# Attention values in four 32-column tiles, row sums over tile pairs added on GpSimd

### What does this kernel compute?

```python
x = x + gnn(layernorm(x), adj, Wq, Wk)          # 3327 tokens, 128 features
h = rmsnorm(layernorm(x), ln1_w)                # the attention block
q = rope(h @ wq.T)      # 4 heads of 32
k = rope(h @ wk.T)      # 2 key/value heads of 32, each for two query heads
v = h @ wv.T
att = softmax(causal(q @ k.T / sqrt(32)))       # over 3327 tokens
y = att @ v
u = layernorm(x) + y @ wo.T
flat = rmsnorm(u, ln2_w)                        # then: router, top 2 of 8 experts,
...                                             # each silu(flat @ w1.T) * (flat @ w3.T) @ w2.T
```

### Which lines change?

`V` loses its column of ones and its padding, and each of the four heads gets a product of its own, into 32 partitions of the same PSUM bank (columns 0 to 255). The row sums are separate products with a 32-column matrix of ones, into columns 256 to 511 of that bank. For tiles before the diagonal, POOL first adds two neighbouring `E` tiles in place, so that one sum product serves two tiles; the two diagonal tiles are summed alone. `E` gets seven buffers in place of four. At a block's end DVE takes the reciprocal of the sums and multiplies, one 128-row product per half block goes through `wo`, and DVE adds the result to `U` from PSUM. ACT makes the rows of `U` during the attention, where DVE made them in the projection. The preparation of expert weights starts at tile 20 in place of 8, POOL's other work is spread along the tiles, and one moment computation is moved ahead of the last graph tile.

```diff
-VM = 64
-VG = HD + 1
-EBUF = 4
+EBUF = 7
...
+        def summed_at(i, p):
+            return min(2 * p + 4, slots(i) - 1)
...
         def stats_slot(i):
-            return min(8, slots(i) - 1)
+            return min(4, slots(i) - 1)
...
-        WEIGHTS_FROM = 8
+        WEIGHTS_FROM = 20
... (POOL)
-            def attention_out(b):
-                pool.wait_ge(zr_ready, b + 1)
-                for g in range(NKV):
-                    pool.tensor_tensor(Z[:, g, :, :, 0:C], Z[:, g, :, :, 0:C], <reciprocals>, ALU.mult)
-                for g in range(NKV):
-                    for h in range(2):
-                        pool.tensor_tensor(U[:, 2 * b:2 * b + 2, :], U[:, 2 * b:2 * b + 2, :], Z[:, g, :, h, 0:C],
-                                           ALU.add).then_inc(out_step, 1)
+            def pair_sum(i, p):
+                n = tile_number(i, 2 * p)
+                pool.wait_ge(e_ready, n + 2)
+                pool.wait_ge(pv_done, n + 1)
+                both, more = E[n % EBUF], E[(n + 1) % EBUF]
+                if p == 0:
+                    both = both.rearrange("p (a q) -> p a q", q=BT)[:, :, P:BT]
+                    more = more[:, 0:2 * BT].rearrange("p (a q) -> p a q", q=P)
+                pool.tensor_tensor(both, both, more, ALU.add).then_inc(e_paired, 1)
...
+            for i in range(NB):
+                for k in range(slots(i)):
+                    if k % 2 == 1 and k < 2 * i:
+                        pair_sum(i, k // 2)
+                    n = tile_number(i, k)
+                    if weight_of(n):
+                        low_half(n)
+                    routing_along(n)
... (ACT, in exp_tile)
-                wait(act, pv_done, n + 1 - EBUF)
+                if n >= EBUF:
+                    act.wait_ge(e_summed, sum_of_tile(n - EBUF) + 1)
...
+            def u_rows(i):
+                act.wait_ge(u_ready, 1 if i < LAST else 2)
+                for t in range(2 * i, 2 * i + 2):
+                    act.activation(U[:, t, :], X1[:, t, :], ACT.Identity, scale=stat[:, 3, t:t + 1],
+                                   bias=stat[:, 6, t:t + 1]).then_inc(u_done, 1)
... (DVE)
+            def normal_values(b):
+                dve.wait_ge(ot_ready, b + 1)
+                link(dve.reciprocal(OT[:, BT:2 * BT], OT[:, BT:2 * BT]))
+                dve.tensor_tensor(OT[:, 0:BT], OT[:, 0:BT], OT[:, BT:2 * BT], ALU.mult).then_inc(ot_normal, 1)
+
+            def add_output(b):
+                dve.wait_ge(z_ready, b + 1)
+                dve.wait_ge(u_done, 2 * (b + 1))
+                dve.tensor_tensor(U[:, 2 * b:2 * b + 2, :], U[:, 2 * b:2 * b + 2, :],
+                                  score_banks(out_number(b))[:, 0, 0:2 * C].rearrange("p (t c) -> p t c", t=2),
+                                  ALU.add).then_inc(out_step, 1)
... (PE, in values)
-                for g in range(NKV):
-                    dst = ps[VM * g:VM * g + VM, 6, :].rearrange("p (h q) -> p h q", h=2)
-                    src = E[n % EBUF][:, g * 512:(g + 1) * 512].rearrange("p (h q) -> p h q", h=2)
-                    ...
-                    ins = pe.matmul(dst, V[:, 2 * j + u, g, :], src, start=k == 0, stop=k == slots(i) - 1,
+                q0 = P if k == 1 else 0
+                for h in range(NH):
+                    w = BT - q0
+                    ins = pe.matmul(ps[HD * h:HD * h + HD, 6, q0:BT], V[:, 2 * j + u, h // 2, :],
+                                    E[n % EBUF][:, h * w:(h + 1) * w], start=k == 0, stop=k == slots(i) - 1,
                                     skip_group_check=True)
...
+            def sums(i, k):
+                n = tile_number(i, k)
+                if k < 2 * i:
+                    pe.wait_ge(e_paired, i * (i - 1) // 2 + k // 2 + 1)
+                q0 = P if k == 1 else 0
+                for h in range(NH):
+                    w = BT - q0
+                    ins = pe.matmul(ps[HD * h:HD * h + HD, 6, BT + q0:2 * BT], ones[:, 0:HD],
+                                    E[n % EBUF][:, h * w:(h + 1) * w], start=False, stop=k == slots(i) - 1,
+                                    skip_group_check=True)
+                ins.then_inc(e_summed, 1)
+
+            def through_wo(b):
+                pe.wait_ge(ot_normal, b + 1)
+                r = out_number(b)
+                pair_free(r)
+                for t in range(2):
+                    ins = pe.matmul(score_banks(r)[:, 0, t * C:(t + 1) * C], OT[:, t * P:(t + 1) * P], Wo,
+                                    start=True, stop=True)
...
                     values(i, k)
+                    for p in range(i):
+                        if summed_at(i, p) == k:
+                            sums(i, 2 * p)
+                    if k >= 2 * i:
+                        sums(i, k)
+                    if i > 0 and k == 2:
+                        through_wo(i - 1)
                     next_scores(i, k)
-                    if i > 0 and k < 2:
-                        through_wo(i - 1, k)
```

More of the change, by code:

```diff
@@ L107, in graph_ffn_program @@
         Ks = sb("Ks", [P, NKV, TP], F16)
-        V = sb("V", [P, NT, NKV, VM], F32)
+        V = sb("V", [P, NT, NKV, HD], F32)
+        E_last = sb("E_last", [P, 1024], F32)
         adj2 = adj_bytes[:, :].rearrange("p (s t c) -> p s t c", s=2, t=NT)
@@ L137, in graph_ffn_program @@
         Wr = cut(NE)
-        WoA = cut(2 * (C + 1)).rearrange("p (h c) -> p h c", h=2)
+        Wo = cut(C)
         ln1 = cut(1)
@@ L182, in graph_ffn_program @@
         H16 = Qs[:, :, :, :].rearrange("p b h t -> p (b h t)")[:, 0:NT * HW16].rearrange("p (t c) -> p t c", t=NT)
-        E = [tmp[:, 1024 * k:1024 * k + 1024] for k in range(EBUF)]
         h_bytes = H1[:, :, :].rearrange("p t c -> p (t c)")
-        Z = h_bytes[:, 2048:2048 + 8 * (C + 1)].rearrange("p (g t h c) -> p g t h c", g=NKV, t=2, h=2)
+        E = ([tmp[:, 1024 * k:1024 * k + 1024] for k in range(4)]
+             + [h_bytes[:, 1280 + 1024 * k:2304 + 1024 * k] for k in range(2)] + [E_last[:, :]])
         sl = [tmp[:, 768 * k:768 * k + 768] for k in range(2)]
@@ L196, in graph_ffn_program @@
         m8 = sb("m8", [P, 2, NH], F32)
-        zr = sb("zr", [P, NKV, 2, 2], F32)
         LG = sb("LG", [P, NT, NE], F32)
@@ L227, in graph_ffn_program @@
         dve_step = sem("dve_step")
-        zr_ready, z_scaled, out_step = sem("zr_ready"), sem("z_scaled"), sem("out_step")
+        e_paired, e_summed, ot_normal, out_step = map(sem, ("e_paired", "e_summed", "ot_normal", "out_step"))
         act_step = sem("act_step")
@@ L243, in graph_ffn_program @@
         x_kept, share_step, blend_step = sem("x_kept"), sem("share_step"), sem("blend_step")
-        stats_done, u_done = sem("stats_done"), sem("u_done")
+        stats_done, u_ready, u_done = sem("stats_done"), sem("u_ready"), sem("u_done")
         proj_done, v_done, rope_parts, rope_sum, qh_done, ql_done = map(sem, (
@@ L247, in graph_ffn_program @@
         a_ready, m_ready, negm_done = map(sem, ("a_ready", "m_ready", "negm_done"))
-        rows_read, z_ready, z_read = sem("rows_read"), sem("z_ready"), sem("z_read")
+        rows_read, z_ready = sem("rows_read"), sem("z_ready")
         s_ready, e_ready, pv_done, ot_ready = map(sem, ("s_ready", "e_ready", "pv_done", "ot_ready"))
@@ L311, in pair_number, with out_number, sums_up_to, sum_number @@
         def pair_number(i, k):
-            return tile_number(i, k) + 2 * max(0, i - 1) + (min(k - 2, 2) if i > 0 and k > 2 else 0)
-        def out_number(b, t):
-            return pair_number(b + 1, 2 + t) + 1 if b + 1 < NB else tile_number(NB, 0) + 2 * LAST + t
+            return tile_number(i, k) + max(0, i - 1) + (1 if i > 0 and k > 3 else 0)
+        def out_number(b):
+            return pair_number(b + 1, 3) + 1 if b + 1 < NB else tile_number(NB, 0) + LAST
+        def summed_at(i, p):
+            return min(2 * p + 4, slots(i) - 1)
+        def sums_up_to(i):
+            return i * (i + 3) // 2
+        def sum_number(i, k):
+            return sums_up_to(i) + (k // 2 if k < 2 * i else i + k - 2 * i)
+        def sum_of_tile(n):
+            i = next(i for i in range(NB) if n < tile_number(i + 1, 0))
+            return sum_number(i, n - tile_number(i, 0))
         def score_banks(r):
             return ps[:, 2 + r % 2 * 2:4 + r % 2 * 2, :]
-        def out_slot(i):
-            return min(5, slots(i) - 1)
         def stats_slot(i):
-            return min(8, slots(i) - 1)
+            return min(4, slots(i) - 1)
         LAST = NB - 1
         AHEAD = 3
-        WEIGHTS_FROM = 8
+        WEIGHTS_FROM = 20
         def group_start(g):
@@ L540, in _, with low_half @@
                     rope_add(i)
-            def attention_out(b):
-                pool.wait_ge(zr_ready, b + 1)
-                for g in range(NKV):
-                    pool.tensor_tensor(Z[:, g, :, :, 0:C], Z[:, g, :, :, 0:C],
-                                       zr[:, g, :, :].unsqueeze(3).to_broadcast([P, 2, 2, C]),
-                                       ALU.mult).then_inc(z_scaled, 1)
```

(140 more changed lines are left out.)

2 lines of the change are left out of this document (removed).

### What did one profiled run look like?

The page is one execution under the profiler, slowest core; times in us unless marked ns, Lnnn a source line. Parts: engine busy times, 40 slices in busy tenths (PEclk is TensorE's granted clock), DMA queues, the critical chain, the costliest instruction groups (busy, mean ns, idle before and its releaser), DMA issues.

```text
span 995.4 us, 18494 instructions
## 1 busy us (share of the span) xinstructions
PE 843.3 (85%) x6268; PEld 520.6 (52%) x6268; DVE 716.8 (72%) x1523; ACT 546.8 (55%) x841; POOL 319.3 (32%) x368
## 2 busy tenths in 40 slices
PE   3669999999997678898598989989998991699990
PEld 2458888888886523343244333333342221588880
DVE  5889999999998974476376777768774124377773
ACT  2458888888886414463454344544456662366650
POOL 3410000000004701343234617351413524177672
PEclk9899999999999968799799999999999995799995
DMA  9203544635532359999200001000000000222215
GB/s 323 107 2 139 218 196 154 258 141 208 207 138 39 93 187 149 150 150 143 68 1 1 1 12 38 10 9 1 33 1 0 22 12 3 55 75 68 75 60 206
DMA packets 57621, 93.33 MB, mean 94 GB/s; under 512 B 4748, under 2 KB 49000, under 8 KB 53690
## 3 DMA queue, kind: packets, MB, share of 16 engines
q1 hardware_dynamic: 53754, 85.27, 32.9%
q0 software_dynamic: 3776, 6.88, 2.0%
HBM read 63.67 MB, written 24.27 MB: 88 GB/s over the span
## 4 chain that ended last, share of the span: by engine, by line
PE 39%; DVE 28%; issue 19%; POOL 7%; DMA 4%; ACT 2%; SPq 0%; DVEq 0%; POOLq 0%; ACTq 0%
PE ps L1548 13%; PE ps L1527 7%; DVE U L987 6%; PE ps L1692 5%; PE ps L1495 5%; DVE tmp L980 5%; DVE cm L1096 4%; POOL slot_outs L661 3%; DMA half_bytes<-in_w 2%; DVE U L910 2%; PE ps L1704 2%; POOL adj_bytes L562 1%; POOL U L554 1%; PE ps L1416 1%; POOL H L547 1%
## 5 line engine op out<-in xcount | busy, mean ns | idle before, releaser
L1096 DVE TENSOR_REDUCE cm<-ps 128x2 f32<-128x512 f32 (+1 forms) x364 | 224.5, 667 | 109.6 <-PE ps L1495 108.5
L792 ACT ACTIVATE tmp<-ps 128x1024 f32<-128x1024 f32 (+1 forms) x182 | 180.4, 993 | 217.2 <-PE ps L1527 178.4
L1548 PE MATMUL ps<-tmp,V 128*64 128x512 f32 (+1 forms) x728 | 198.0, 622 | 23.1 <-ACT tmp L792 19.0
L1416 PE MATMUL ps<-half_bytes 128*128 128x256 f16 x1014 | 139.6, 275 | 1.4 <-DVE half_bytes L952 1.4
L1429 PE MATMUL ps<-Qs,U 128*128 128x257 f16 x676 | 131.5, 274 | 3.0 <-DVE U L987 1.3
L1431 PE MATMUL ps<-Qs,U 128*128 128x129 f16 x676 | 122.3, 221 | 0.0
L1495 PE MATMUL ps<-Ks,Qs 128*128 128x256 f16 (+1 forms) x728 | 113.3, 279 | 7.0 <-DVE cm L1096 7.0
L714 ACT ACTIVATE tmp<-ps 128x512 f32<-128x512 f32 x169 | 100.9, 597 | 33.2 <-PE ps L1416 32.5
L980 DVE SCALAR_TENSOR_TENSOR tmp<-adj_bytes,tmp 128x512 f32<-128x512 int32 x169 | 115.2, 682 | 3.1 <-ACT tmp L714 2.7
L1527 PE MATMUL ps<-Qs,Ks 128*128 128x512 f16 (+1 forms) x364 | 114.8, 388 | 1.2 <-DVEq L1118 1.2
L987 DVE TENSOR_TENSOR U<-tmp,U 128x512 f16<-128x512 f32 x169 | 115.1, 681 | 0.1
(11 more groups left out here) (164 smaller groups left out, 1114.8 us busy)
## 6 DMA issues: line engine op xcount, KB each, us to landing
adj_bytes<-in_adj SPq DMA_DIRECT2D x26, 1664.0 KB, 10.0
slot_rows<-blank SPq DMA_DIRECT2D x6, 2405.0 KB, 42.6
half_bytes<-in_w SPq DMA_DIRECT2D x3, 1536.0 KB, 10.2
Qs<-slot_rows SPq DMA_DIRECT2D x33, 130.0 KB, 2.2
adj_bytes<-in_rope SPq DMA_DIRECT2D x1, 3328.0 KB, 11.6
Qs<-half_bytes SPq DMA_DIRECT2D x24, 64.0 KB, 2.0
slot_outs<-Qs POOLq DMA_INDIRECT x66, 2.6
X<-in_x SPq DMA_DIRECT2D x2, 512.0 KB, 7.5
```

The source lines that it names most:

```text
L792: act.activation(dst, pair, ACT.Exp, scale=SCALE).then_inc(e_ready, 1)
L1096: dve.tensor_reduce(cm[:, t, 2 * g:2 * g + 2, j:j + 1].rearrange("p h j -> p (h j)"), row_bank(a_seen)[:, 0:2 * keys].rearrange("p (h k) - ...
L1416: ins = pe.matmul(ps[:, m % GRING, w * BT:(w + 1) * BT], qa[:, 0, jt * P:(jt + 1) * P], ka[:, 1, i * BT:(i + 1) * BT], start=(k == 0), sto ...
L1548: ins = pe.matmul(dst, V[:, 2 * j + u, g, :], src, start=k == 0, stop=k == slots(i) - 1, skip_group_check=True)
```

### How fast was the old version?

| | |
|---|---|
| median of three runs | 996.56 us (993.39 to 999.08) |
| profiled execution, its own time | 998.39 us |
| span of the profile | 995.4 us |
| busy: PE, DVE, ACT, POOL | 843.3, 716.8, 546.8, 319.3 us |
| mean granted clock of PE | 0.932 of full speed |
| PE busy, 550 to 630 us (attention) | 75.19 of 80 us |
| DVE, ACT, POOL busy there | 61.03, 35.26, 38.97 us |
| PE busy, 710 to 790 us (attention, late) | 76.68 of 80 us |

### What did the forecast say?

The prediction took TensorE (PE) to bound the attention. Gains of 14, 12, 5 and 5 us summed to 36 us, less 2 us for DVE's new operations, giving 962 us, between 937 and 990.

### Faster or slower?

The edit cost 0.92% of the run time.

The changed kernel takes 1005.74 us (median of 8 runs, 1002.57 to 1008.03) against 996.73 us (8 runs): ratio 1.0092, 95% interval 1.0071 to 1.0114. It is slower by 0.9%. The later runs were timed on other chips, on which the kernel before took 989 or 1001 us, so they are compared by their ratios to the kernel before, and a difference of ratios is turned into microseconds by 996.6. The changed kernel itself was timed on the first chip only, so such a difference assumes that its ratio holds on the others. By the bare medians the differences come out otherwise (62.0 us in place of 54.6 for the first run); where that changes a reading, both are given.

The account below looks back on a forecast made before the run.

Parts of the forecast that it names:

- PE bounds the attention, values fall to 0.6 us, a sum costs the same, 14 us less: Attention: eight narrow value instructions and sums paid once per two tiles take 0.9 us a tile against 1.01; 14 us less.
- the floor of 0.65 us: Attention values: issuing eight short instructions was taken to need 0.65 us, 0.08 us each, as in the old output product.
- output products 12 us less: Output products at block ends: from 26 times 0.65 us to 13 times about 0.35 us, 12 us less.
- 5 us less after the last block: After the last block: POOL's 2.03 and 3.15 us give way to three short DVE operations, 5 us less.
- 5 us less by taking the rows of `U` off DVE: The U rows on DVE held 2% of the chain; POOL's rope work then becomes the limit, so 5 us less.
- The four forecast gains: 14 us in attention, 12 us of output products, 5 us after the last block, 5 us of U rows: 36 us.
- DVE's new operations cost 2 us: DVE, busy 224.5 us with row maxima, was to cost 2 us by its new operations.
- the POOL sum of 2.0 us hides: Attention: POOL's 128x1024 sum takes 2.0 us against about 2.9 us per tile pair, so hides, except where POOL scatters rows.
- The way to the slower side: Attention: values and a sum take 0.85 us each, 49 us more, 22 us returned elsewhere: about 1023 us; slower 0.12.

Follow-up runs that it names:

- the first run: POOL's pair additions cut to 8 columns, all else as in the changed kernel: 943.78 us, ratio 0.9544 to the kernel before.

### Why was the prediction wrong?

**The main cause.** The pair additions on POOL made the kernel slower. With them cut from 1024 to 8 columns, and all else as in the change, the kernel took 943.8 us, 0.954 of the kernel before, where the change took 1.009: by these ratios, each to the kernel before on the same chip, they cost 54.6 us (62.0 by the bare medians, since the two kernels ran on different chips), and without them the change gains 45 us. Two things make up that price.

First, while POOL reads its tiles, DVE's operations with two inputs in SBUF stand still. The multiply of 128x256 at each block's end took 1.72 us on average and 0.425 us without the additions; operations of the router on 16 to 96 columns took up to 2.3 us instead of 0.2 when they met one addition. DVE was busy 349 us in the attention instead of 299. When POOL was kept as long (2.47 us a pair) by writing constants, which read nothing, the multiply stayed at 0.425 us and the kernel took 0.980 of the time before: by the ratios 28.9 us belong to the reading. The Trainium skill says this in "SBUF — State Buffer", section "Who interferes with whom": a DVE instruction with two SBUF inputs contends with a GpSimd instruction that reads SBUF, not with one that only writes it, and whichever comes second waits until the first has finished. The runs here agree on both halves: a multiply of 128x256 took 2.35 us beside an addition, ending 0.28 us after it as it had started 0.28 us after it, and 0.425 us beside a write.

Second, POOL executes in order, and the time that it is occupied has a price of its own: with the writes PE waited 12 us for sums that POOL released late (1.9 us in the changed kernel), and the last tiles were paced by POOL's writes and scatters. By the ratios this part is the other 25.7 us, but how the price divides is open. In the run with the writes the experts' weights came late, and PE stood 13.6 us for ACT, which waited for them; this the changed kernel and the one with 8-column additions do not have. By the bare medians the two parts are 23.6 and 38.4 us. An estimate from these numbers is 24 to 43 us for the reading and 12 to 38 us for the occupied time.

**Forecast: PE bounds the attention, values fall to 0.6 us, a sum costs the same, 14 us less. The products came out nearly so.** Eight short instructions took 0.57 us and a sum 0.43 us, below the floor of 0.65 us assumed from the output product. Busy time fell from 198.0 us to 187.7 us (121.5 for values, 66.2 for sums), 10 us. That PE bounds the attention did not hold: PE idled 79.8 us there, where it had idled 41.0 us. The Trainium skill, "TensorEngine Tiling (Array Packing)", section "Theoretical Speedup", gives up to 4 times for a dimension of 32 and up to 2 times for one of 64. The trace agrees nearly: from two tiles to four, 1.01 us became 0.57 us.

**Forecast: output products 12 us less. Measured: 8 us.** They fell from 19.6 to 11.8 us of PE.

**Forecast: 5 us less after the last block. Measured: 3.5 us.** From the last product of the attention to the block's moments it went from 8.2 us (822.24 to 830.48) to 4.7 us (835.24 to 839.95).

**Forecast: 5 us less by taking the rows of `U` off DVE. Measured: 1.4 us.** The first value product came at 369.35 us instead of 370.75.

**A gain that the forecast left out.** In the kernel before, PE stood 13.3 us for ACT, which waited for the transfer of the experts' weights; the changed kernel prepares these weights later and has no such stop. The four forecast gains came to 23 us of 36, and this one was not in the sum. So the new costs are larger than the 9 us by which the kernel got slower, and it is in part luck that the kernel without the additions (0.954 of the time before) comes near the forecast (0.965).

**Forecast: DVE's new operations cost 2 us. This step failed.** The forecast gave no reason for so little. The reciprocal of 128x256 takes 1.74 us, 22.7 us in all, and the multiply 22.3 us; they stand ahead of the row maxima in DVE's order, and PE needs those maxima. PE waited 31.5 us for the multiply. With the output product three tiles later, that wait fell to 3.8 us, the waits for row maxima rose from 11.1 to 31.0 us, and the kernel got no faster (1.020 of the time before). With reciprocal and multiply on 8 columns it took 0.982, 27.6 us less than the change by the ratios; with the additions cut as well, they were worth 14.9 us.

**Forecast: the POOL sum of 2.0 us hides. This is the step that turned the forecast.** Its length was about right (2.36 us for a full tile). It hid from PE's own waits, which name POOL for only 1.9 us, but not from DVE, which it held; the forecast weighed the sum's length against that of a pair of tiles, and did not ask what DVE could do while POOL added. The forecast of 962 us was 0.965 of the time before; the change with the additions cut to 8 columns measured 0.954, and with each tile summed by PE alone 0.967.

**The way to the slower side, that four column tiles do not overlap,** did not happen: the values took 0.57 us, not 0.85. The kernel got slower by a way that the forecast did not name.

### What carries over to other kernels?

Before work goes to GpSimd because GpSimd is idle, list VectorE's operations with two inputs in SBUF that will run beside it, and count each as long as the GpSimd operation that it may meet, or the row of them: a two-column operation was held 7.2 us across three additions in a row. Here 78 additions saved 33 us of TensorE products, of which 12 us were felt, and cost 55 us or more. A wait of TensorE names the last releaser: moving the question later only moved most of it from one VectorE line to the next, and a shorter queue on VectorE was what helped.

### What did the runs show of the hardware?

- The reciprocal on DVE is dear by column: 0.195 us for 8 columns in the kernel before, 1.744 us for 256 here, 6.2 ns a column; a multiply of the same 256 columns takes 0.425 us. In the changed kernel it stayed between 1.740 and 1.753 us, but each of these began before the addition that it met. A reciprocal of 128x6 that began 0.07 us after an addition took 0.18 us: with one input it was not held.
- The addition to U, which reads one input from PSUM and one from SBUF, was not held either: 0.409 us on average.
- A cast of 128x2 to 128x12 with one input in SBUF was held all the same: up to 1.98 us beside the additions, and up to 0.97 us beside writes of 0.95 us, with a median of 0.17 us. So writes on POOL are not free for DVE either.
- With more idle gaps of PE its clock fell as well: the granted clock in the two stretches of the attention was 0.95 and 0.96 of 2.4 GHz before, 0.92 and 0.89 after, and 0.97 with the additions cut. After a wait of 3.5 us for the router the clock stood at the lower level, 1.2 GHz (0.50 of full from 815.2 to 820 us, 1.00 before the wait and from 821 us on), and a value product in the timeline took 1.08 us that takes 0.64 us a little later:

```profile
815.03 0.19 PE L1612 MATMUL ps<-chosen,tab 128*128 128x16 f16 x1 [3.54 <-DVE chosen L1207]
...
815.20 1.08 PE L1545 MATMUL ps<-tmp,V 128*32 128x256 f32 x8
...
821.72 0.64 PE L1545 MATMUL ps<-H,V 128*32 128x256 f32 x8
```
